# A graph network's dot product attention: VectorE's second weighing, fading, first product and reduction, and one TensorE sum, in another place of each batch

## The chip, the cores and the metric

The program runs on one core of one Trainium2 chip. The metric is the device time of one execution in microseconds. Three runs of the kernel before are shown, and one more execution was taken with the hardware profiler.

## The reference, cut to what matters

Four graph layers over the same 6250 nodes and 100000 edges follow each other, each with a residual and a layer norm. The change touches the third, a dot product attention with 8 heads of 32 channels:

```python
q = (h @ Wq + bq).reshape(n, HEADS, HEAD_DIM) * scaling
k = (h @ Wk + bk).reshape(n, HEADS, HEAD_DIM)
v = (h @ Wv + bv).reshape(n, HEADS, HEAD_DIM)
s = jnp.einsum('ehd,ehd->eh', q[row], k[col])
m = jax.ops.segment_max(s, row, num_segments=n)
p = jnp.exp(s - m[row])
denom = jax.ops.segment_sum(p, row, num_segments=n)
attn = p / denom[row]
out = jax.ops.segment_sum(attn[:, :, None] * v[col], row, num_segments=n)
```

## The kernel before

The edges are sorted by node into groups of 128 that belong to one window of 128 nodes each. Eight groups make a batch, and the pass `te` (one call of `attention_pass` with kind "dot") has 104 batches, written out one after the other on every engine. Each engine has its own function `step(t, j)`, called for t = 0, 1, 2 and so on. The order of the calls in it is the order of the engine's queue, set by hand. Engines wait for each other through counting semaphores. `b` and `n` name the two buffers of this batch and of its neighbour.

For a batch t the work is this, with the stage's line in the profile:

- GpSimd gathers keys and values of the eight groups by an indirect DMA each (L1310), three batches deep (`RING`). The gather of a pair waits until TensorE's sums have read the buffer (`s_summed`). Ahead of the gathers of batch t it weighs the third pair of batch t - 3 (`weigh_by_pool`, L1298).
- ScalarE makes one-hot matrices from the groups' places (L1517, L1519, L1525, L1531), the exponentials (L1489, `weights`), the fading factor (L1536) and weighs the fourth pair (L1507, `scale_last`).
- TensorE brings the queries of the nodes to the edges (`query`, L1344, four pairs into `te_ps_q`). VectorE multiplies them with the gathered keys (`multiply`, L1654, four products of two groups) and adds up the channels of a head (`reduce`, L1659, four times) into `te_joined`, the logits.
- The maximum over each node's edges is a scan: TensorE transposes the logits (`flat`, L1372), VectorE scans forward (`scan_forward`, L1669) and backward (`scan_back`, L1674), TensorE picks the ends (`ends`, L1380, L1381), VectorE scans the row of ends forward and backward (L1679, L1684) and takes how far the peak of the running window falls (`drop`, L1689), TensorE spreads both (`columns`, L1389, L1390), VectorE makes the peaks (`widen`, L1694, and `top`, L1699), TensorE transposes them (`back`, L1396), and VectorE subtracts them from the logits (`subtract`, L1707).
- A batch later, VectorE weighs two pairs of values with the exponentials (`weigh`, L1586: pair 0 is the first weighing, pair 1 the second). TensorE sums each group into its window (`sums`, L1365, groups 0 to 7, into four buffers `te_ps_u`). VectorE fades the accumulator (`fade_first`, L1621, accumulator times factor, both in SBUF) and adds the eight sums to it (`add`, L1611). An addition waits for the one before it, and sum k waits until buffer k % 4 has been added.

So VectorE's step t holds the products, reductions and scans of batch t, the weighings, the fading and additions 0 to 3 of batch t - 1, and additions 4 to 7 of batch t - 2. The first product of batch t + 1 is already in step t. The texts count from one: the second weighing is pair 1, the fourth product is `multiply(t, b, ring, 3)`, the eighth addition `add(..., 7, ...)`, the seventh sum `sums(t - 1, n, 6)`.

Of the kernel before, what the change touches and what calls it, by code (L numbers as in the profile page):

```python
# [1136 lines left out]
def attention_pass(nc, c, stage, order, tables, table, width, acc, Y, H, C, kind, node=None, value_c0=0, queries=None, early=None, beside=None):  # L1137
# [13 lines left out]
    RING = 3 if dot else 4  # L1151
# [11 lines left out]
    with ExitStack() as stack:  # L1163
# [59 lines left out]
        def lives(t):  # L1223
            return not isinstance(t, int) or 0 <= t < NBT
# [16 lines left out]
        with nc.Block() as block:  # L1241
# [81 lines left out]
            def _(pe):  # L1323
# [68 lines left out]
                def back(t, b):  # L1392
                    if not lives(t):
                        return
                    apart(pe, s_peak, t + 1, s_passed_pe)
                    pe.transpose(ps_r[:, 0:H9], peak[0:H9, :], c.ident[0:H9, 0:H9]).then_inc(s_back, 1)  # L1396
# [3 lines left out]
                def step(t, j):  # L1400
                    nonlocal windows_j
                    windows_j = j
                    b, n = j % 2, 1 - j % 2
                    if dot:
# [12 lines left out]
                        windows.ahead(t + 1, 0)  # L1417
                        columns(t, b)
                        sums(t - 1, n, 5)
                        sums(t - 1, n, 6)  # L1420
                        windows.ahead(t + 1, 1)
                        back(t, b)
                        windows.turn_over()
                    elif beside is not None:
                        u = t - LAG
# [143 lines left out]
            def _(dve):  # L1569
# [200 lines left out]
                def step(t, j):  # L1770
                    b, n, ring = j % 2, 1 - j % 2, t % RING
                    rp = (t - 1) % RING
# [3 lines left out]
                    if dot:  # L1776
                        if t == 0:
                            multiply(t, b, ring, 0)
                        reduce(t, b, 0)
                        multiply(t, b, ring, 1)  # L1780
                        windows.ahead(t + 1, 0)
                        add(t - 2, 4, -12, j)
                        reduce(t, b, 1)
                        weigh(t - 1, n, rp, 0)
                        multiply(t, b, ring, 2)
                        windows.ahead(t + 1, 1)
                        add(t - 2, 5, -11, j)
                        reduce(t, b, 2)
                        multiply(t, b, ring, 3)
                        add(t - 2, 6, -10, j)  # L1790
                        reduce(t, b, 3)
                        weigh(t - 1, n, rp, 1)
                        scan_forward(t, b)
                        add(t - 2, 7, -9, j)
                        scan_back(t, b)
                        fade_first(t - 1, n, -8, j)
                        add(t - 1, 0, -8, j)
                        row_scan_forward(t, b)
                        add(t - 1, 1, -7, j)
                        row_scan_back(t, b)  # L1800
                        drop(t, b)
                        add(t - 1, 2, -6, j)
                        add(t - 1, 3, -5, j)
                        widen(t, b)
                        top(t, b)
                        multiply(t + 1, n, (t + 1) % RING, 0)
                        subtract(t, b)
                        windows.turn_over()
                        return
                    else:  # L1810
                        if t == 0 or not gat:
                            sum_parts(t, b)
                        weigh(t - 1, n, rp, 0)
                        add(t - 2, 4, -12, j)
                        meet(t, b, ring)
                        add(t - 2, 5, -11, j)
                        weigh(t - 1, n, rp, 1)
                        leak(t, b)
                        add(t - 2, 6, -10, j)
                        if gat:  # L1820
                            join(t, b)
                        add(t - 2, 7, -9, j)
# [1191 lines left out]
```

## Time and profile before

| what | value |
|---|---|
| median of three runs | 8614.72 us (8607.03 to 8627.43) |
| profiled execution | 8613.59 us, its span 8611.9 us |
| mean granted TensorE clock over the span | 0.756 of full speed |
| busy share of the span: TensorE, VectorE, ScalarE, GpSimd | 69%, 67%, 53%, 69% |
| indirect gathers of all passes like this one (L1310) | 3328, 3276.4 us busy on GpSimd |
| additions to the accumulator in the pass (L1611) | 832, 0.42 us each |

The span has many stages with different limits, so the shares of the whole tell little about one pass. The dot product pass can be told in the trace by its tiles, whose names begin with `te_`; its products start between 4876.3 and 6218.5 us. A window view gives the busy time of each engine in one stretch. The timeline gives start and duration of each instruction, with the idle time of its engine ahead of it and what ended that in brackets. The granted clock is the share of TensorE's full 2.4 GHz, so 0.50 is 1.2 GHz.

### The profile page before, as it was taken

Reading aid. Unit: us, or ns where it says so; the run is one execution under the profiler, and the core shown is the slowest. Engines: PE = TensorE matmul, PEld = TensorE weight load, DVE = VectorE, ACT = ScalarE, POOL = GpSimd, SP = SyncE. Lnnn points to the kernel's source line nnn. Section 1 sums busy time; section 2 is a strip of 40 time slices with the busy share of each in tenths; the row PEclk is TensorE's granted clock in tenths of the full one; section 3 lists DMA queues with packets and bytes.
Section 4 is the critical chain, followed back from the end, with each engine's and each line's share of the span. In section 5 each row is a group of like instructions: output and inputs, shape, how many; then the busy total and the mean of one; then the engine's idle time right before and its main releaser. Section 6 shows DMA issues by size and latency. Waiting matters only on the chain. (4 is left out here: it accounts for less than half of the span.)

```text
span 8611.9 us, 140883 instructions
## 1 busy us (share of the span) xinstructions
PE 5941.2 (69%) x34499; PEld 4143.3 (48%) x34499; DVE 5774.1 (67%) x17044; ACT 4577.6 (53%) x14176; POOL 5951.2 (69%) x6036
## 2 busy tenths in 40 slices
PE   7777777777688888677776788888754444455555
PEld 5444545454555555444443455555553333444444
DVE  8998688888799898666666799999942222211114
ACT  7898533333377777433332477777753333333332
POOL 7898477777477776377773377776657777577774
PEclk9999867877588788777778899898975555555556
DMA  1333244444244433344443466666522222111111
GB/s 50 113 116 104 91 134 138 136 135 126 67 108 103 123 108 87 110 133 131 133 133 101 146 188 185 184 188 184 162 72 53 53 53 53 41 27 27 27 27 44
DMA packets 481994, 902.95 MB, mean 105 GB/s; under 512 B 145314, under 2 KB 254780, under 8 KB 480828
## 3 DMA queue, kind: packets, MB, share of 16 engines
q0 software_dynamic: 226304, 550.69, 24.0%
q1 hardware_dynamic: 254908, 343.24, 12.6%
q8 instruction: 319, 5.23, 0.3%
q14 instruction: 463, 3.79, 0.2%
HBM read 820.41 MB, written 73.07 MB: 104 GB/s over the span
## 5 line engine op out<-in xcount | busy, mean ns | idle before, releaser
L1310 POOL DMA_INDIRECT all_Y<-table,all_row x3328 | 3276.4, 984 | 1326.1 <-issue 899.8
L1944 POOL DMA_INDIRECT all_Y<-table,all_row x1664 | 1570.1, 944 | 551.5 <-issue 506.5
L1960 PE MATMUL g1e_ps_u<-all_Y,g1e_onehot 128*128 128x128 f32 x1664 | 428.7, 439 | 618.0 <-DMA all_Y<-table,all_row 449.7
L1365 PE MATMUL be_ps_u<-all_Y,be_onehot 128*128 128x258 f32 x1664 | 649.6, 540 | 255.9 <-DVE all_acc L1611 249.2
L1994 DVE TENSOR_TENSOR all_acc<-all_acc,g1e_ps_u 128x128 f32 x832 | 238.9, 287 | 821.5 <-PE g1e_ps_u L1960 715.4
L1994 DVE TENSOR_TENSOR all_acc<-all_acc,g2e_ps_u 128x64 f32 x832 | 183.6, 221 | 847.4 <-PE g2e_ps_u L1960 740.6
L1960 PE MATMUL g2e_ps_u<-all_Y,g2e_onehot 128*128 128x64 f32 x1664 | 384.9, 408 | 508.3 <-DMA all_Y<-table,all_row 477.3
L1960 PEld LDWEIGHTS g1e_ps_u<-all_Y,g1e_onehot 128*128 128x128 f32 x1664 | 370.4, 328 | 676.2 <-issue 349.5
L1365 PE MATMUL a1e_ps_u<-all_Y,a1e_onehot 128*128 128x264 f32 x1664 | 687.2, 540 | 8.9 <-DVE all_acc L1611 7.9
L1960 PEld LDWEIGHTS g2e_ps_u<-all_Y,g2e_onehot 128*128 128x128 f32 x1664 | 350.2, 311 | 578.1 <-DMA all_Y<-table,all_row 347.1
L1365 PE MATMUL te_ps_u<-all_Y,te_onehot 128*128 128x264 f32 x1664 | 563.9, 448 | 89.3 <-DVE all_Y L1586 66.8
L1365 PEld LDWEIGHTS be_ps_u<-all_Y,be_onehot 128*128 128x128 f32 x1664 | 384.2, 260 | 487.6 <-issue 349.5
L648 POOL TENSOR_SCALAR all_acc<-all_Y,all_acc 128x128 f16<-128x128 f16 x392 | 488.7, 1257 | 45.4 <-DVE all_acc L635 35.3
L1344 PE MATMUL te_ps_q<-all_X,te_turned 128*128 x1664 | 479.8, 427 | 53.0 <-DVE te_product L1654 44.2
L781 PE MATMUL a2e_rank_ps_p<-all_X 128*128 128x512 f16 (+1 forms) x1568 | 448.2, 435 | 0.1
L1977 ACT ACTIVATE g1e_onehot<-g1e_distance 128x1024 f32<-128x1024 f16 x104 | 109.9, 1057 | 636.4 <-PE g1e_ps_u L1960 636.2
L1977 ACT ACTIVATE g2e_onehot<-g2e_distance 128x1024 f32<-128x1024 f16 x104 | 109.9, 1057 | 630.0 <-PE g2e_ps_u L1960 629.9
L681 PE MATMUL rank_dst_ps_p<-all_acc 128*128 128x512 f16 (+1 forms) x1568 | 350.2, 345 | 105.5 <-POOL all_acc L648 105.4
L1507 ACT ACTIVATE all_Y<-all_Y 128x32 f32<-128x32 f32 x1664 | 412.4, 340 | 0.0
L743 DVE TENSOR_SCALAR all_X<-all_Y,all_acc 128x832 f16<-128x832 f16 x784 | 388.6, 496 | 35.2 <-PE a2e_rank_ps_p L781 35.1
L1365 PEld LDWEIGHTS te_ps_u<-all_Y,te_onehot 128*128 128x128 f32 x1664 | 307.7, 207 | 212.8 <-DVE all_Y L1586 118.3
L1365 PEld LDWEIGHTS a1e_ps_u<-all_Y,a1e_onehot 128*128 128x128 f32 x1664 | 366.1, 250 | 82.7 <-issue 14.6
(573 smaller groups left out, 16289.0 us busy)
## 6 DMA issues: line engine op xcount, KB each, us to landing
all_Y<-table,all_row POOLq DMA_INDIRECT x4992, 2.5
a1e_place_row<-places_dst SPq DMA_DIRECT2D x52, 512.0 KB
a2e_place_row<-places_dst SPq DMA_DIRECT2D x52, 512.0 KB
be_place_row<-places_src SPq DMA_DIRECT2D x52, 512.0 KB
te_place_row<-places_src SPq DMA_DIRECT2D x104, 256.0 KB, 4.5
all_Y<-lows_dst SPq DMA_DIRECT2D x98, 256.0 KB
all_Y<-codes_dst SPq DMA_DIRECT2D x98, 256.0 KB
all_acc<-lows_src SPq DMA_DIRECT2D x49, 512.0 KB
```

The source lines that it names most:

```text
L648: pool.tensor_scalar(self.row1[b][:, k, :], self.kept.half16, self.row[b][:, k:k + 1], self.kept.other_t[:, t * 8 + k:t * 8 + k + 1], ALU. ...
L681: last = pe.matmul(ps[:, 0:a1 - a0], self.row1[b][:, k, :], self.column1[b][:, k, a0:a1], start=first, stop=final)
L743: dve.tensor_scalar(self.column1[b][:, k, :], self.kept.lane16, self.column[b][:, k:k + 1], self.kept.other_t[:, t * 8 + k:t * 8 + k + 1], ...
L781: last = pe.matmul(ps[:, 0:a1 - a0], self.row1[b][:, k, :], self.column1[b][:, k, a0:a1], start=first, stop=final)
L1310: pool.indirect_dma_start(out=rows[:, r, k, :], out_offset=None, in_=table, in_offset=bass.IndirectOffsetOnAxis(ap=order.row[:, t * 8 + k: ...
L1344: last = pe.matmul(ps_q[pair % 2][:, j * HC:(j + 1) * HC], turned[b][:, k * P:(k + 1) * P], queries[:, bass.ds(windows.at(windows_j, chunk ...
L1365: pe.matmul(ps_u[k % 4][:, 0:R], onehot[b][:, k, :], rows[:, t % RING, k, WEIGHT0:value_c0 + HC] if dot else summand[:, b, k, :], start=Tr ...
L1507: last = act.activation(values[:, :, h], values[:, :, h], ACT.Copy, scale=rows[:, r, k, WEIGHT0 + h:WEIGHT0 + h + 1])
L1944: pool.indirect_dma_start(out=rows[:, r, k, :], out_offset=None, in_=table, in_offset=bass.IndirectOffsetOnAxis(ap=order.row[:, t * 8 + k: ...
L1960: last = pe.matmul(ps_u[u][:, k * width:(k + 1) * width], onehot[b][:, k, :], rows[:, r, k, :], start=True, stop=True)
L1977: act.activation(onehot[t % MARKS][:, :, :], distance[:, :, :], ACT.Relu, scale=-1.0, bias=1.0).then_inc(s_onehot, 1)
L1994: dve.tensor_tensor(mine, mine, ps_u[(t - 1) % AHEAD][:, k * width:(k + 1) * width], ALU.add).then_inc(s_added, 1)
```

## The change

VectorE's `step` for the dot product pass is written in another order, and in TensorE's `step` the seventh sum goes from ahead of the transposition of the peaks to behind it.

```diff
--- before.py
+++ after.py
@@ -1417,9 +1417,9 @@
                         windows.ahead(t + 1, 0)
                         columns(t, b)
                         sums(t - 1, n, 5)
-                        sums(t - 1, n, 6)
                         windows.ahead(t + 1, 1)
                         back(t, b)
+                        sums(t - 1, n, 6)
                         windows.turn_over()
                     elif beside is not None:
                         u = t - LAG
@@ -1776,7 +1776,7 @@
                     if dot:
                         if t == 0:
                             multiply(t, b, ring, 0)
-                        reduce(t, b, 0)
+                            reduce(t, b, 0)
                         multiply(t, b, ring, 1)
                         windows.ahead(t + 1, 0)
                         add(t - 2, 4, -12, j)
@@ -1786,24 +1786,25 @@
                         windows.ahead(t + 1, 1)
                         add(t - 2, 5, -11, j)
                         reduce(t, b, 2)
+                        weigh(t - 1, n, rp, 1)
                         multiply(t, b, ring, 3)
                         add(t - 2, 6, -10, j)
                         reduce(t, b, 3)
-                        weigh(t - 1, n, rp, 1)
+                        add(t - 2, 7, -9, j)
                         scan_forward(t, b)
-                        add(t - 2, 7, -9, j)
+                        fade_first(t - 1, n, -8, j)
                         scan_back(t, b)
-                        fade_first(t - 1, n, -8, j)
                         add(t - 1, 0, -8, j)
                         row_scan_forward(t, b)
                         add(t - 1, 1, -7, j)
                         row_scan_back(t, b)
+                        add(t - 1, 2, -6, j)
                         drop(t, b)
-                        add(t - 1, 2, -6, j)
+                        multiply(t + 1, n, (t + 1) % RING, 0)
                         add(t - 1, 3, -5, j)
                         widen(t, b)
                         top(t, b)
-                        multiply(t + 1, n, (t + 1) % RING, 0)
+                        reduce(t + 1, n, 0)
                         subtract(t, b)
                         windows.turn_over()
                         return
```

The first place is VectorE from the third reduction of a batch to its backward scan. `te_joined` are the logits, `all_Y` the gathered rows (L1586 the weighing), `te_ps_u` the sums; an ISA or TENSOR_LOAD row sets a register with a window's address, and the scans are listed as SCALAR_TENSOR_TENSOR. Before:

```order
L1659 TENSOR_REDUCE te_joined0<-te_product0 128x8x2
L1654 TENSOR_TENSOR te_product1<-te_ps_q1,all_Y 128x512
L1611 ISA
L1611 TENSOR_TENSOR all_acc<-all_acc,te_ps_u2 128x264
L1659 TENSOR_REDUCE te_joined0<-te_product1 128x8x2
L1586 TENSOR_TENSOR all_Y<-all_Y 128x2x256
L1669 SCALAR_TENSOR_TENSOR te_forward<-te_flags0,te_ps_l 72x128
L1611 ISA
L1611 TENSOR_TENSOR all_acc<-all_acc,te_ps_u3 128x264
L1674 SCALAR_TENSOR_TENSOR all_Y<-te_flags0,te_forward 72x128
L1621 ISA
L1621 TENSOR_TENSOR all_acc<-all_acc,te_fade1 128x264
```

After:

```order
L1659 TENSOR_REDUCE te_joined0<-te_product0 128x8x2
L1586 TENSOR_TENSOR all_Y<-all_Y 128x2x256
L1654 TENSOR_TENSOR te_product1<-te_ps_q1,all_Y 128x512
L1611 ISA
L1611 TENSOR_TENSOR all_acc<-all_acc,te_ps_u2 128x264
L1659 TENSOR_REDUCE te_joined0<-te_product1 128x8x2
L1611 ISA
L1611 TENSOR_TENSOR all_acc<-all_acc,te_ps_u3 128x264
L1669 SCALAR_TENSOR_TENSOR te_forward<-te_flags0,te_ps_l 72x128
L1621 ISA
L1621 TENSOR_TENSOR all_acc<-all_acc,te_fade1 128x264
L1674 SCALAR_TENSOR_TENSOR all_Y<-te_flags0,te_forward 72x128
```

The second weighing (L1586) has gone from behind the fourth reduction to ahead of the fourth product, the eighth addition (`te_ps_u3`) ahead of the forward scan, and the fading (L1621) ahead of the backward scan (L1674).

The second place is VectorE from the row's backward scan (L1684) to the first reduction of the next batch (L1659). Before:

```order
L1684 SCALAR_TENSOR_TENSOR te_row_peak0<-te_turns0,te_row_forward 1x144
L1689 TENSOR_TENSOR te_fall<-te_row_peak1,te_row_peak0 1x8
L1611 ISA
L1611 TENSOR_TENSOR all_acc<-all_acc,te_ps_u2 128x264
L1611 ISA
L1611 TENSOR_TENSOR all_acc<-all_acc,te_ps_u3 128x264
L1694 SCALAR_TENSOR_TENSOR all_Y<-te_flags0,te_ps_r,all_Y 72x128
L1699 SCALAR_TENSOR_TENSOR all_Y<-te_flags0,te_ps_r,all_Y 72x128
L1654 TENSOR_TENSOR te_product0<-te_ps_q0,all_Y 128x512
L1707 TENSOR_TENSOR te_argument0<-te_joined0,te_ps_r 128x64
L1659 TENSOR_REDUCE te_joined1<-te_product0 128x8x2
```

After:

```order
L1684 SCALAR_TENSOR_TENSOR te_row_peak0<-te_turns0,te_row_forward 1x144
L1611 ISA
L1611 TENSOR_TENSOR all_acc<-all_acc,te_ps_u2 128x264
L1689 TENSOR_TENSOR te_fall<-te_row_peak1,te_row_peak0 1x8
L1654 TENSOR_TENSOR te_product0<-te_ps_q0,all_Y 128x512
L1611 ISA
L1611 TENSOR_TENSOR all_acc<-all_acc,te_ps_u3 128x264
L1694 SCALAR_TENSOR_TENSOR all_Y<-te_flags0,te_ps_r,all_Y 72x128
L1699 SCALAR_TENSOR_TENSOR all_Y<-te_flags0,te_ps_r,all_Y 72x128
L1659 TENSOR_REDUCE te_joined1<-te_product0 128x8x2
L1707 TENSOR_TENSOR te_argument0<-te_joined0,te_ps_r 128x64
L1654 TENSOR_TENSOR te_product1<-te_ps_q1,all_Y 128x512
```

The third addition (`te_ps_u2`) now stands ahead of the fall (L1689), the next batch's first product (L1654) between fall and fourth addition, and its reduction (L1659) ahead of the subtraction (L1707).

The third place is TensorE from the fourth and fifth sums of a batch to the next queries. Before:

```order
L1365 MATMUL te_ps_u<-all_Y,te_onehot 128x264 x2
L1110 TENSOR_LOAD all_window
L1389 MATMUL te_ps_r<-all_ones,te_row_peak 72x1 x2
L1390 MATMUL te_ps_l<-te_fall,te_onehot 128x8
L1365 MATMUL te_ps_u<-all_Y,te_onehot 128x264 x2
L1110 TENSOR_LOAD all_window
L1396 MATMUL te_ps_r<-all_ident,all_Y 128x72
L1344 ISA
```

After:

```order
L1365 MATMUL te_ps_u<-all_Y,te_onehot 128x264 x2
L1110 TENSOR_LOAD all_window
L1389 MATMUL te_ps_r<-all_ones,te_row_peak 72x1 x2
L1390 MATMUL te_ps_l<-te_fall,te_onehot 128x8
L1365 MATMUL te_ps_u<-all_Y,te_onehot 128x264
L1110 TENSOR_LOAD all_window
L1396 MATMUL te_ps_r<-all_ident,all_Y 128x72
L1365 MATMUL te_ps_u<-all_Y,te_onehot 128x264
L1344 ISA
```

One of the two sums (L1365) that stood between the columns (L1389, L1390) and the transposition of the peaks (L1396) now follows the transposition.

## Rows read from the trace of the kernel before

**Rows 1.** Windows: us; busy PE, PEld, DVE, ACT, POOL; granted clock, DMA share, GB/s.
```profile
4883.03:6220.87 1337.84, 1102.91 (x4718) 756.00 (x4718) 1245.41 (x2771) 1043.94 (x3178) 939.24 (x918) 0.91 0.63 185
5470.00:5505.00 35.00, 30.21 (x112) 21.26 (x112) 31.02 (x65) 24.89 (x72) 22.57 (x23) 0.80 0.62 173
5617.40:5620.80 3.40, 3.40 (x10) 2.66 (x9) 3.40 (x8) 3.30 (x6) 1.85 (x3) 0.50 0.78 210
```

**Rows 2.** Timeline of VectorE: the pass's first and last forward scan, of 104.
```profile
4883.03 0.42 DVE L1669 TENSOR_TENSOR_SCAN te_forward<-te_flags,te_ps_l 72x128 f32<-72x128 bf16 x1 [0.87 <-PE te_ps_l L1372]
...
6220.87 0.41 DVE L1669 TENSOR_TENSOR_SCAN te_forward<-te_flags,te_ps_l 72x128 f32<-72x128 bf16 x1
```

**Rows 3.** Groups by line, VectorE, whole pass (busy us, mean ns, idle before).
```profile
L1586 DVE TENSOR_TENSOR all_Y<-all_Y 128x512 f32<-128x512 f32 x206 | 176.3, 856 | 15.0
```

**Rows 4.** Waits over the pass: us in total, times, longest.
```profile
PE te_ps_u L1365 <- DVE all_Y L1586: 64.3, 156, 1.5
...
DVE all_acc L1611 <- DVE all_acc L1611: 21.4, 96, 0.6
...
DVE te_argument L1707 <- PE te_ps_r L1396: 17.2, 23, 0.8
```

**Rows 5.** Timeline of a clean batch (start, duration us), from its backward scan.
```profile
5599.52 0.41 DVE L1674 TENSOR_TENSOR_SCAN all_Y<-te_flags,te_forward 72x128 f32<-72x128 bf16 x1
...
5599.85 0.40 DVE L1621 TENSOR_TENSOR all_acc<-all_acc,te_fade 128x264 f32 x1
...
5600.56 0.20 PE L1381 MATMUL te_ps_r<-te_row_peak,all_ones 1*1 1x8 f32 x2
...
5600.69 1.16 PE L1365 MATMUL te_ps_u<-all_Y,te_onehot 128*128 128x264 f32 x4
...
5600.80 0.44 DVE L1679 TENSOR_TENSOR_SCAN te_row_forward<-te_turns,te_ps_r 1x144 f32<-1x144 f32 x1
...
5601.49 0.44 DVE L1684 TENSOR_TENSOR_SCAN te_row_peak<-te_turns,te_row_forward 1x144 f32<-1x144 f32 x1
...
5601.96 0.16 DVE L1689 TENSOR_TENSOR te_fall<-te_row_peak 1x8 f32<-1x8 f32 x1
...
5602.15 0.43 DVE L1611 TENSOR_TENSOR all_acc<-all_acc,te_ps_u 128x264 f32 x1
...
5602.68 0.36 PE L1390 MATMUL te_ps_l<-te_fall,te_onehot 1*128 1x8 f32 x2
...
5602.79 0.43 DVE L1611 TENSOR_TENSOR all_acc<-all_acc,te_ps_u 128x264 f32 x1 [0.21 <-DVE all_acc L1611]
...
5603.52 0.35 DVE L1699 SCALAR_TENSOR_TENSOR all_Y<-te_flags,te_ps_r,all_Y 72x128 f32<-72x128 bf16 x1
...
5604.02 0.25 PE L1396 MATMUL te_ps_r<-all_ident,all_Y 72*128 72x72 f32 x1
...
5604.72 1.13 PE L1344 MATMUL te_ps_q<-all_X,te_turned 128*128 x4 [0.45 <-DVE te_product L1654]
```

**Rows 6.** Timeline of the same clean batch, its end.
```profile
5609.43 1.28 POOL L1298 TENSOR_TENSOR all_Y<-all_Y 128x512 f32<-128x512 f32 x1
...
5609.71 0.68 DVE L1659 TENSOR_REDUCE te_joined<-te_product 128x16 f32<-128x512 f32 x1
...
5610.53 0.74 DVE L1586 TENSOR_TENSOR all_Y<-all_Y 128x512 f32<-128x512 f32 x1
...
5610.74 0.27 PE L1372 MATMUL te_ps_l<-all_ident,te_joined 128*72 128x128 f32 x1
```

**Rows 7.** Timeline of the batch after it, which meets half clock.
```profile
5617.04 1.75 PE L1344 MATMUL te_ps_q<-all_X,te_turned 128*128 x4 [0.45 <-DVE te_product L1654]
...
5621.89 1.89 PE L1344 MATMUL te_ps_q<-all_X,te_turned 128*128 x8
...
5622.67 1.28 POOL L1298 TENSOR_TENSOR all_Y<-all_Y 128x512 f32<-128x512 f32 x1
...
5623.04 1.47 DVE L1586 TENSOR_TENSOR all_Y<-all_Y 128x512 f32<-128x512 f32 x1
```

## Prediction

> **What bounds the kernel now.** I took the windows view first, for the dot product pass alone, since nothing else is touched. Between the first and the last forward scan of the pass lie 1337.84 us [rows 1, 2], 103 batch lengths, so 12.99 us for a batch. VectorE is busy for 1245 of those 1338 us (93%), TensorE for 1103 (82%), ScalarE for 1044, GpSimd for 939 [rows 1]. That says VectorE bounds it, but two more things are in the same rows: the granted clock is 0.91 over the pass and 0.80 in a stretch of long batches, and where it is 0.50, between 5617.4 and 5620.8 us, TensorE is busy all the time. Counting the starts of the forward scans between those two rows [rows 2], 52 batches take 12.35 us on average, 30 take 13.29 and 21 take 14.14. The first kind saw the full clock (2.4 GHz), the others one or two stretches at half (1.2 GHz). So I need two sums, for a batch at full clock and for one that meets half clock, and the shares of the two.
>
> I then went through one clean batch in the timeline, with times from the start of the backward scan, at 5599.52 us [rows 5, 6]. The places where VectorE does not run back to back:
> - Neighbours overlap by 0.08 us (a scan of 0.41 us, the next start after 0.33), unless the next one needs the one before.
> - The forward row scan begins at 1.28, 0.04 after TensorE's last product for the ends finishes (1.24). The fading and one addition lie in that time.
> - The fourth addition starts 0.21 us after the third has ended, since it waits for it; 96 such waits make 21.4 us [rows 4].
> - The second weighing, at 11.01, takes 0.74 us instead of the first one's 0.68. In the slow batch it takes 1.47 [rows 7]. GpSimd's weighing ends at 5610.71 and 5623.95, and the second weighing of VectorE ends 0.56 us after it both times, at 5611.27 and 5624.51. Reductions and products beside it (5609.71: 0.68 us) are not lengthened. Over the pass a weighing takes 856 ns on average [rows 3]: with the first of each pair at 0.68, the second has 1.03, so 0.35 us a batch are lost to GpSimd.
> - The subtraction waits for TensorE's transposition of the peaks, 17.2 us in 23 times [rows 4]: 0.17 us a batch, all in batches with half clock.
>
> The Trainium skill (SBUF — State Buffer, section "Who interferes with whom") states that a VectorE instruction with two SBUF inputs and a GpSimd instruction that reads SBUF exclude each other, the one that starts later being held. The trace agrees, by the 0.56 us twice over.
>
> **The change, part by part.** No instruction is added or removed on any engine; SP and GpSimd keep their order.
>
> *Second weighing ahead of the fourth product.* It starts at 8.86 instead of 11.01 (the steps are summed below). GpSimd's weighing starts 9.9 after the backward scan (5609.43 less 5599.52 [rows 6]), and its start hangs on gathers that TensorE releases, which do not come sooner. So the weighing is over at 9.54 and the two no longer meet: minus 0.05 in a clean batch, minus 0.7 to 0.8 in a slow one. Bounds, should they still meet: 0 and 1.28, the whole of GpSimd's. I take no meeting, since 0.36 us lie between.
>
> *What it no longer covers.* The forward scan needs the transposition of the logits, which ends 1.30 us after the last reduction starts (5609.71 to 5611.01 [rows 6]). The reduction (with the wait for its own end) takes 0.82 up to the next start, and only the eighth addition, 0.33, now stands between: 1.15, so the scan waits, plus 0.18.
>
> *Fading before the backward scan.* The row scan still cannot start before 1.28, as TensorE's answer to the backward scan takes that long. The fading leaves that shadow and VectorE idles there for 0.6 us instead. Plus 0.33. This is the dearest part of the change. Below nothing it can't be, since the ends are already waited for; above, it would be 0.40, the fading's whole length. I take the start-to-start figure.
>
> *Third addition, fall, product, fourth addition.* The fall no longer follows the row scan directly (0.47 becomes 0.36), and the fourth addition no longer waits for the third (0.64 becomes 0.35): minus 0.40. The fall starts at 2.68 instead of 2.44. TensorE's columns end 1.08 after it [rows 5], at 3.76, and the widening is due at 3.80, so no wait, with 0.04 to spare; I keep plus 0.1 as its upper bound.
>
> *First reduction of the next batch ahead of the subtraction, peaks ahead of a sum.* The reduction takes the product's place between peak and subtraction, 0.60 us. The peak starts at 4.18, its transposition ends 0.75 later (5603.52 to 5604.27 [rows 5]), at 4.93; the subtraction is due at 5.05. Nothing in a clean batch. In a slow one the transposition no longer stands behind the seventh sum, whose matmuls take about 1.1 us then, and of the 0.17 us a batch most goes.
>
> Sum for a clean batch: plus 0.33, plus 0.18, minus 0.05, minus 0.40 is plus 0.06 on 12.32: **12.38 us**, with the columns' bound 12.48.
>
> *A batch with half clock.* Here the gain is taken back by TensorE. In the slow batch [rows 7] the third pair of queries starts at 5617.04 and the last of the next batch's queries ends at 5623.78, 6.74 us on, almost without a gap. Before, the transposition of the logits behind it (11.78) was hidden by the port wait. Now the seventh sum stands ahead of that chain: it starts when the peaks are transposed, at 4.93, takes 0.58 (half of 1.16 for two [rows 5]) and the chain ends at 12.25. Transposition of the logits 0.3, forward scan, fading, backward scan 0.65: **13.2 us**, where 13.29 stood. GpSimd's weighing ends by 12.4 there and the fading is due at 12.9, so they pass each other. A batch of 14.14 followed on one in which TensorE stood idle behind the blocked weighing (64.3 us in 156 waits [rows 4]); that wait goes, and I expect few of them.
>
> **What decides: the share of batches with half clock.** In the clean batch TensorE is little used from 1.2 to 5.2: two sums (1.16 us), columns, two more sums of the same length, transposition, and a pause up to the queries at 5.20 [rows 5]. In the slow batch the clock fell about 0.4 us after that stretch, at 5617.4 [rows 1, 7]. The changed order makes this lull thinner: the columns come 0.24 later, one sum instead of two follows them, the next waits for the peaks until 4.93. Between 2.33 and 5.2 there are then some 0.85 us of sums instead of 1.16. So I expect the clock to fall more often, not less. Before, 51 of 103 batches met half clock. With 55%, few of them twice: 45% at 12.38, 50% at 13.2, 5% at 14.1 is 12.88 us, 0.11 less than 12.99. Times 103 that is 11 us. The profiled execution took 8613.59 us (span 8611.9), 1 us below the median of 8614.72; 8614 less 11 is about **8602 us**. Break-even is at (12.99 less 12.38) over (13.2 less 12.38), 74% of batches, if none is of the long kind.
>
> The Trainium skill (TensorE: Matmul & The Clock Gate, section "What's actually happening") states that the clock follows how busy the engine was just before. The trace agrees, 0.50 right behind the lull; the rule speaks against this change and is the rival on the slow side below.
>
> **Rivals.**
> - *Faster: the clock falls no more often.* For it: the queries behind the lull no longer wait for a product, and TensorE's idle time at the blocked weighing goes. 60% at 12.38 and 40% at 13.2 is 12.71, minus 0.28 times 103, minus 29 us: 8585. If every batch were clean: minus 63 us, 8551.
> - *Slower: the thinned lull drops the clock in nearly every batch.* The place is the stretch between columns and queries, the price 0.82 us for each batch beyond 74%. For it: the lull was already thin enough for half of the batches, and it loses a quarter of its work. All at 13.2: plus 0.21 times 103, 8636; with a fifth of them at 14.1 it is 13.38, 8654. Against it: shorter batches, and no wait at the third sum.
> - *The port moves.* The fading multiplies two SBUF operands as well and is due at 12.05, 0.64 after GpSimd's weighing ends (11.4). If gathers come later by more than that (they wait for the eighth sum, which now ends about 0.4 later), the fading is held, by up to 1.28. At 0.3 us in every second batch the gain is gone and more: 8618.
> - That the change does nothing is excluded: the order of both engines differs in every batch.
>
> **Numbers.** My forecast has 0.42, the faster rival 0.28, the slower one 0.24, the port 0.06. A measurement of this kernel tells some 0.2%, 17 us, from no change, so 8597 and 8632 are the borders. Of my forecast's 0.42 I give 0.09 to the faster side (a share of half clock near 48%), 0.03 to the slower; of the port's, 0.02 to no change and 0.04 to slower. Faster 0.37, same 0.32, slower 0.31. The forecast alone would reach from 8585 to 8620. Both signs hold much, so the range takes in most of both rivals: 8558 to 8648.
>
> **What would show it.** In the profile after: the second weighing at 0.68 (mean of L1586 near 680 ns, not 856); the row scan waiting about 0.5 us for TensorE in each batch, some 55 us in the pass, a wait of 1 us before; the forward scan waiting some 0.1 to 0.2; the fourth addition's wait of 21.4 us gone; the subtraction's 17.2 us nearly gone; clean batches at 12.4. The granted clock of the pass, 0.91 before, should be 0.88 to 0.91; below 0.87 the slower rival holds, at 0.93 or more the faster one. I am wrong in the base if clean batches are not within 0.1 of 12.38, and wrong in the balance if slow ones are not near 13.2.

## The result, and the profile after

| | before | after |
|---|---|---|
| median of 20 runs | 8615.38 us (8598.4 to 8627.43) | 8628.94 us (8620.85 to 8643.46) |
| ratio | | 1.0016, 95% interval 1.001 to 1.0022 |
| profiled execution | 8613.59 us | 8639.42 us, its span 8637.7 |
| first to last forward scan of the pass | 1337.84 us | 1343.36 us |
| a batch | 12.99 us | 13.04 us |
| mean granted clock in the pass | 0.91 | 0.89 |

The change made the kernel 13.6 us slower. I had forecast about 13 us less than before. In the two profiled executions the pass differs by 5.5 us only. What lies outside the pass took 7275.8 us in the profile of before, 7277.1 us in that of one experiment below, and 7285 to 7298 us in those of the changed kernel and of the other eleven, none of which touch it. So the profiled execution of before was short outside the pass, and its pass may then be one of the longer ones. How much its length varies from one execution to the next was not measured. The mean granted clock over a whole execution was 0.744 to 0.750 in the 20 of the changed kernel, and 0.751 to 0.758 in those of the kernel before that ran beside the experiments. So the lower clock is no accident of the two executions with a profile.

The windows view of the changed kernel, with the columns of [rows 1]: the whole pass, a stretch of a long batch, and a clean batch.

```profile
4897.51:6240.87 1343.36, 1100.56 (x4719) 789.92 (x4720) 1207.18 (x2772) 1047.49 (x3181) 949.98 (x918) 0.89 0.63 184
5473.50:5480.30 6.80, 6.57 (x19) 5.16 (x20) 5.91 (x13) 3.58 (x7) 3.88 (x4) 0.50 0.56 162
5707.90:5720.50 12.60, 9.87 (x46) 6.64 (x46) 11.66 (x29) 9.93 (x31) 9.68 (x10) 1.00 0.66 189
```

VectorE has 38 us less to do than in [rows 1] and the pass is no shorter. In the long batch the clock is at half for 6.8 us on end, and TensorE is busy for 6.57 of them. In the clean batch it is 1.00.

Counted by the granted clock, the 103 batches of either pass fall into three kinds: full clock throughout, one short stretch at half (as in the third line of [rows 1]), and one long stretch (as in the second line here).

| batches, and their mean length | before | after |
|---|---|---|
| full clock throughout | 53, 12.39 us | 39, 12.61 us |
| a short stretch at half | 33, 13.35 us | 39, 12.96 us |
| a long stretch at half | 17, 14.15 us | 25, 13.85 us |

The batches with half clock became shorter, and there are more of them, 64 against 50. Most batches at full clock take one and the same time, 12.31 us before and 12.55 us after; these are the clean ones of the text.

The groups of VectorE over the pass, second weighing and first together in the first row, then the row's forward scan and the fading:

```profile
L1586 DVE TENSOR_TENSOR all_Y<-all_Y 128x512 f32<-128x512 f32 x206 | 143.8, 698 | 0.0
...
L1679 DVE TENSOR_TENSOR_SCAN te_row_forward<-te_turns,te_ps_r 1x144 f32<-1x144 f32 x103 | 45.5, 442 | 56.3 <-PE te_ps_r L1381 56.3
...
L1621 DVE TENSOR_TENSOR all_acc<-all_acc,te_fade 128x264 f32 x102 | 43.3, 425 | 0.5 <-issue 0.3
```

The port wait is gone, as forecast: 698 ns for a weighing, where [rows 3] had 856. The row scan now waits 56.3 us, forecast as 55. The waits over the pass, answering to [rows 4]:

```profile
PE te_ps_r L1380 <- DVE all_Y L1674: 102.6, 103, 1.7
PE te_ps_r L1389 <- DVE te_fall L1689: 87.7, 103, 1.5
...
DVE te_row_forward L1679 <- PE te_ps_r L1381: 56.3, 103, 0.9
...
DVE all_acc L1611 <- DVE te_joined L1659: 34.2, 102, 0.7
...
DVE te_forward L1669 <- PE te_ps_l L1372: 12.6, 38, 1.6
...
DVE te_product L1654 <- PE te_ps_q L1344: 11.6, 31, 0.8
...
DVE all_Y L1694 <- PE te_ps_l L1390: 11.5, 27, 0.8
...
PE te_ps_u L1365 <- DVE all_Y L1586: 0.3, 1, 0.3
```

The fourth addition's wait (21.4 us), the subtraction's (17.2 us) and TensorE's behind the weighing (64.3, now 0.3) are gone. In their place stand the row scan, the addition behind the last reduction (34.2), the forward scan (12.6), products that wait for queries (11.6) and the widening (11.5). TensorE's own waits for VectorE have grown, ahead of the ends (L1380) from 54.7 to 102.6 us and ahead of the columns (L1389) from 53.5 to 87.7. The kernel before:

```profile
PE te_ps_r L1380 <- DVE all_Y L1674: 54.7, 103, 1.3
PE te_ps_r L1389 <- DVE te_fall L1689: 53.5, 92, 1.5
```

The timeline of a clean batch of the changed kernel, from its backward scan to the next one:

```profile
5707.94 0.41 DVE L1674 TENSOR_TENSOR_SCAN all_Y<-te_flags,te_forward 72x128 f32<-72x128 bf16 x1
...
5709.23 0.44 DVE L1679 TENSOR_TENSOR_SCAN te_row_forward<-te_turns,te_ps_r 1x144 f32<-1x144 f32 x1 [0.55 <-PE te_ps_r L1381]
...
5710.60 0.21 DVE L1689 TENSOR_TENSOR te_fall<-te_row_peak 1x8 f32<-1x8 f32 x1
...
5711.38 0.36 PE L1390 MATMUL te_ps_l<-te_fall,te_onehot 1*128 1x8 f32 x2
...
5711.67 0.71 PE L1365 MATMUL te_ps_u<-all_Y,te_onehot 128*128 128x264 f32 x2
...
5711.78 0.41 DVE L1694 SCALAR_TENSOR_TENSOR all_Y<-te_flags,te_ps_r,all_Y 72x128 f32<-72x128 bf16 x1
...
5712.22 0.35 DVE L1699 SCALAR_TENSOR_TENSOR all_Y<-te_flags,te_ps_r,all_Y 72x128 f32<-72x128 bf16 x1
...
5718.42 0.68 DVE L1659 TENSOR_REDUCE te_joined<-te_product 128x16 f32<-128x512 f32 x1
...
5719.42 0.43 DVE L1611 TENSOR_TENSOR all_acc<-all_acc,te_ps_u 128x264 f32 x1 [0.32 <-DVE te_joined L1659]
...
5719.45 0.27 PE L1372 MATMUL te_ps_l<-all_ident,te_joined 128*72 128x128 f32 x1
...
5719.83 0.42 DVE L1669 TENSOR_TENSOR_SCAN te_forward<-te_flags,te_ps_l 72x128 f32<-72x128 bf16 x1
...
5720.49 0.42 DVE L1674 TENSOR_TENSOR_SCAN all_Y<-te_flags,te_forward 72x128 f32<-72x128 bf16 x1
```

Read against [rows 5, 6]: the row scan starts 1.29 after the backward scan, with 0.55 us idle ahead of it, and the fall 2.66 after it. The columns end at 5711.74, 1.14 behind the fall, where it was 1.08. The widening starts at 3.84, takes 0.41 instead of 0.35 us, and the peak follows 0.44 behind it and not 0.38, at 4.28, where I had 4.18. Only one sum (two matmuls, x2) stands between the columns and the peaks. The reduction at 5718.42 is followed by the addition at 5719.42, 1.00 later, not by a weighing 0.82 later; the forward scan starts 1.41 after the reduction, where I had 1.34. From backward scan to backward scan it is 12.55 us.

### The profile page after: what moved, and what is told of

Read it like the earlier page. It is cut to its first block and busy times, and to the rows that moved or that the text cites. A ratio compares the mean times of both kernels' runs of the same rounds, so it can differ in the third digit from the quotient of the medians.

```text
span 8637.7 us, 140883 instructions
## 1 busy us (share of the span) xinstructions
PE 5964.9 (69%) x34499; PEld 4192.6 (49%) x34499; DVE 5737.5 (66%) x17044; ACT 4581.8 (53%) x14176; POOL 5991.8 (69%) x6036
## 3 DMA queue, kind: packets, MB, share of 16 engines
q1 hardware_dynamic: 254908, 343.24, 12.6%
## 5 line engine op out<-in xcount | busy, mean ns | idle before, releaser
L1365 PE MATMUL be_ps_u<-all_Y,be_onehot 128*128 128x258 f32 x1664 | 651.4, 541 | 257.4 <-DVE all_acc L1611 250.7
L1365 PE MATMUL a1e_ps_u<-all_Y,a1e_onehot 128*128 128x264 f32 x1664 | 699.8, 548 | 7.4 <-DVE all_acc L1611 6.1
L1365 PEld LDWEIGHTS be_ps_u<-all_Y,be_onehot 128*128 128x128 f32 x1664 | 385.2, 261 | 489.1 <-issue 349.8
L1365 PE MATMUL te_ps_u<-all_Y,te_onehot 128*128 128x264 f32 x1664 | 585.7, 457 | 13.6 <-DVE all_acc L1611 11.7
L1344 PE MATMUL te_ps_q<-all_X,te_turned 128*128 x1664 | 498.8, 434 | 33.4 <-DVE te_product L1654 22.6
L1344 PEld LDWEIGHTS te_ps_q<-all_X,te_turned 128*128 128x128 f32 x1664 | 367.6, 224 | 128.6 <-issue 57.5
L1365 PEld LDWEIGHTS a1e_ps_u<-all_Y,a1e_onehot 128*128 128x128 f32 x1664 | 373.2, 255 | 80.8 <-issue 11.4
```

What stands on the lines that cost most here:

```text
L1344: last = pe.matmul(ps_q[pair % 2][:, j * HC:(j + 1) * HC], turned[b][:, k * P:(k + 1) * P], queries[:, bass.ds(windows.at(windows_j, chunk ...
L1365: pe.matmul(ps_u[k % 4][:, 0:R], onehot[b][:, k, :], rows[:, t % RING, k, WEIGHT0:value_c0 + HC] if dot else summand[:, b, k, :], start=Tr ...
```

## The experiments

Two theories stood against each other. **Theory C**: the share of batches that meet half clock decides, and the change thinned TensorE's lull between columns and queries. **Theory S**: VectorE's new in-order waits decide. All times are medians, the ratio is to the kernel before, run beside each; the batch is the length of the pass by the forward scans over 103, the clock is that of the pass, both from one profiled execution. The kernel before itself took 8615 us beside the first four runs and 8622 to 8626 us beside the others, so a difference of medians from two groups of runs is uncertain by some 10 us; the ratios leave that out.

| run | us | ratio (95%) | batch us | clock |
|---|---|---|---|---|
| after | 8628.9 | 1.0016 (1.001 to 1.0022) | 13.04 | 0.89 |
| sum_ahead | 8648.6 | 1.0038 (1.0026 to 1.005) | 13.19 | 0.89 |
| fade_behind | 8648.4 | 1.0037 (1.0024 to 1.005) | 13.19 | 0.83 |
| weigh_only | 8643.4 | 1.0032 (1.002 to 1.0044) | 13.21 | 0.91 |
| no_self_wait | 8634.2 | 1.0019 (1.001 to 1.0027) | 13.05 | 0.88 |
| products_back | 8667.5 | 1.0057 (1.0043 to 1.007) | 13.37 | 0.83 |
| fill_after | 8585.9 | 0.9963 (0.9949 to 0.9976) | 12.62 | 1.00 |
| fill_fade | 8564.3 | 0.9936 (0.9923 to 0.995) | 12.41 | 1.00 |
| fill_before | 8585.3 | 0.9962 (0.9948 to 0.9975) | 12.55 | 1.00 |
| fill_columns | 8593.5 | 0.9963 (0.9949 to 0.9977) | 12.66 | 0.99 |
| fill_elsewhere | 8686.9 | 1.0077 (1.0063 to 1.009) | 13.63 | 0.91 |
| reordered | 8559.5 | 0.9925 (0.9911 to 0.9938) | 12.36 | 1.00 |
| reordered2 | 8520.0 | 0.9883 (0.9867 to 0.99) | 11.94 | 1.00 |

### The seventh sum back ahead of the peaks

```diff
 sums(t - 1, n, 5)
+sums(t - 1, n, 6)
 windows.ahead(t + 1, 1)
 back(t, b)
-sums(t - 1, n, 6)
```

> The change with the seventh sum put back ahead of the transposition of the peaks. Theory C (the clock): moving this sum thinned TensorE's work between columns and queries, so the granted clock of the pass fell from 0.91 to 0.89; with the sum back the clock is 0.90 or more, long batches (13.8 us) are rarer, and the time is 5 to 10 us under the changed kernel's. Theory S (stalls of VectorE): what the change lost is in the clean batch, 12.55 us where 12.38 was worked out; here the transposition stands behind 0.6 us more of TensorE, the subtraction waits 0.1 to 0.2 us for it, clean batches take 12.65 to 12.75 and the time is 5 to 15 us above the changed kernel's, whatever the clock.

20 us above the changed kernel, the sign that theory S has, a little more than its 5 to 15, and not by its mechanism in the clean batch: that stayed at 12.55 us. The subtraction waits for the peaks again:

```profile
DVE te_argument L1707 <- PE te_ps_r L1396: 43.5, 57, 0.8
```

That is 43.5 us in 57 times over the pass, where the changed kernel has none. Batches with a short stretch at half clock take 13.39 us here and 12.96 in the changed kernel. So moving this sum was right, and it is worth 20 us once the reduction stands where it does. The clock did not rise: 0.89 in both, with 59 stretches at half against 64. Theory C was wrong about this sum.

### The fading back behind the backward scan

```diff
 scan_forward(t, b)
-fade_first(t - 1, n, -8, j)
 scan_back(t, b)
+fade_first(t - 1, n, -8, j)
 add(t - 1, 0, -8, j)
```

> The change with the fading put back behind the backward scan. Theory S: the fading then fills the 0.55 us in which VectorE waits for the ends in each batch (56.3 us in the pass), and the forward and backward scan stand side by side, which costs about 0.1 for the one waiting on the other. Clean batches 12.25 to 12.4 us, the wait of the row scan near 0, and since TensorE's chain also runs through the two scans, slow batches gain as well: 15 to 30 us under the changed kernel, 5 to 15 under the one before. Theory C: TensorE's pauses shift, batches become shorter but more of them meet half clock, clock 0.88 or less, and no more than 8 us are gained.

Clean batches fell to 12.35 us, within theory S's 12.25 to 12.4, and still the kernel got 19 us slower than the changed one. Its pass:

```profile
4891.90:6250.51 1358.61, 1155.50 (x4719) 849.58 (x4720) 1228.26 (x2773) 1050.18 (x3177) 940.04 (x918) 0.83 0.64 182
```

The clock is 0.83. Of the 103 lengths between forward scans 57 are near 13.68 us, against 26 of this long kind (13.86) in the changed kernel. The clean batch became 0.2 us cheaper, 78 batches met half clock, and more than half of all did so over a long stretch. This is the run that theory S cannot explain.

### The weighing alone

```diff
 reduce(t, b, 2)
+weigh(t - 1, n, rp, 1)
 multiply(t, b, ring, 3)
 add(t - 2, 6, -10, j)
 reduce(t, b, 3)
-weigh(t - 1, n, rp, 1)
+add(t - 2, 7, -9, j)
 scan_forward(t, b)
-add(t - 2, 7, -9, j)
 scan_back(t, b)
```

> The kernel before with only this of the change: second weighing ahead of the fourth product, eighth addition ahead of the forward scan. Theory P (the port is what the change is worth): the mean of a weighing falls from 856 to about 690 ns, 0.35 us a batch are gained, 20 to 36 us under the kernel before. Theory S: the weighing also covered the reduction's wait for its own end and TensorE's transposition of the logits; without it the last reduction to the forward scan takes about 1.4 us, and the two scans side by side wait for each other, so a clean batch takes about 12.65 instead of 12.32 and eats the port's gain: within 10 us of the kernel before.

A weighing takes 684 ns here, so the port wait is gone, and the kernel is 28 us slower. A clean batch takes 12.66 us as theory S worked out (12.65); but the cost is larger than its 10 us, and 64 batches met half clock, against 50 in the kernel before. This part of the change thus costs time by itself: the weighing had covered the wait behind the last reduction and the transposition of the logits, 0.34 us in every batch, for a port wait that met 0.35 us on average.

### TensorE waits for the reductions' own semaphore

```diff
-apart(pe, s_joined, t + 1, s_passed_pe)
+apart(pe, s_logit if dot else s_joined, t * 4 + 4 if dot else t + 1, s_passed_pe)
...
-if pair == 3:
-    dve.wait_ge(s_logit, t * 4 + 4)
-    dve.sem_inc(s_joined, 1)
```

> The change, with TensorE waiting for the four reductions' own semaphore, so that VectorE no longer waits for the end of its fourth reduction and then signals. Theory S: from the last reduction's start to the eighth addition's it is 0.60 instead of 1.00 us, the forward scan then waits for TensorE's transposition, which starts 0.1 to 0.2 sooner; a clean batch takes 12.3 to 12.4, 10 to 25 us under the changed kernel. Rival: the transposition ends no sooner, the wait only moves from the addition to the forward scan, clean batches stay at 12.5 to 12.55, within 5 us of the changed kernel.

The rival held. The addition follows the reduction after 0.60 us, and the wait has moved on to the forward scan, 52.5 us in 103 times:

```profile
DVE te_forward L1666 <- PE te_ps_l L1372: 52.5, 103, 0.9
```

The transposition ended hardly sooner: a clean batch takes 12.49 us, and the time can't be told from the changed kernel's.

### Products and fall back

```diff
-    reduce(t, b, 0)
+reduce(t, b, 0)
...
-add(t - 1, 2, -6, j)
 drop(t, b)
-multiply(t + 1, n, (t + 1) % RING, 0)
+add(t - 1, 2, -6, j)
 add(t - 1, 3, -5, j)
 widen(t, b)
 top(t, b)
-reduce(t + 1, n, 0)
+multiply(t + 1, n, (t + 1) % RING, 0)
 subtract(t, b)
```

> The changed kernel with the first product behind the peaks, its reduction behind the subtraction, and the third addition behind the fall, as before. By the sums of the prediction this part was worth 0.40 us in a clean batch, less 0.1 for the columns' wait: clean batches 12.85 us instead of 12.55, 20 to 35 us above the changed kernel. Theory C adds that the fall comes 0.2 us sooner and the lull is fuller, so fewer batches meet half clock (clock 0.90 or more) and only 0 to 15 us are lost.

A clean batch takes 12.87 us, 0.32 more, as worked out. The kernel is 39 us slower than the changed one by the medians and 35 by the ratios. The 0.32 us make 33 us if every batch bears them, and the clock fell to 0.83 as well, with 78 batches at half clock; the two were not told apart. So this part is worth 35 to 39 us to the change, and theory C had the sign of its effect on the clock wrong here too: the fall came 0.2 us sooner, yet more batches met half clock.

### TensorE kept busy in the lull

`keep_busy(t, k, count)` is `count` matmuls of the identity by ones, 128 columns, into the buffer that sum k overwrites next; `wait(pe, s_added, (t - 1) * 8 + (k - 3))` ahead of them makes sure that it is free.

```diff
 def ends(t, b):
+    keep_busy(t, 3, 2)
...
 def columns(t, b):
+    keep_busy(t, 5, 2)
     apart(pe, s_fall, t + 1, s_passed_pe)
...
 def back(t, b):
+    keep_busy(t, 6, 1)
     apart(pe, s_peak, t + 1, s_passed_pe)
```

This was put into the changed kernel, into the one with the fading behind, and into the one before (there with 7 in place of 6).

> The changed kernel with five small extra matmuls a batch on TensorE (identity by ones, 128 columns, results overwritten), two ahead of the ends, two ahead of the columns, one ahead of the transposition of the peaks, where it waits for VectorE. Theory C (the clock): with the lull filled the granted clock of the pass rises from 0.89 to 0.97 or more and nearly all batches take 12.55 us instead of 13.04 on average, 35 to 50 us under the changed kernel. Theory S: the time is set by VectorE's and TensorE's own order; more work on TensorE can only lengthen the slow batches, 0 to 20 us more.

> The changed kernel with the fading behind the backward scan, and the same five extra matmuls. Theory C: without them clean batches took 12.35 us but most of the batches met half clock (granted clock of the kernel 0.739) and 33 us were lost against the kernel before; with them nearly all batches are clean, 12.35 to 12.4 us: 70 to 85 us under the run without them, 35 to 55 under the kernel before. Theory S: the fading's old place is bad for another reason, and the run stays within 10 us of the one without the extra matmuls.

> The kernel before with the same five extra matmuls. Theory C: clock 0.97 or more, no batches of 14.1 us and few of 13.3, mean 12.35 to 12.5 us, 50 to 65 us under the kernel before. If the port wait (0.35 us a batch) came from the port alone and not from half clock delaying GpSimd's gathers, it stays at 0.3 us and the gain is 20 to 35 us. Theory S: within 10 us of the kernel before or slower.

All three gained as theory C has it, and the first two in its size: 43 us under the changed kernel, 84 us under the run with the fading behind. The third is 36 us under the kernel before, where 50 to 65 were forecast: clean batches there take 12.45 us with the extras, not 12.31. The clock is 1.00 in all three, and one or two batches still meet half clock. The pass of the second:

```profile
4888.69:6166.42 1277.73, 1127.08 (x5749) 834.88 (x5748) 1216.55 (x2773) 1044.32 (x3181) 957.94 (x918) 1.00 0.67 194
```

TensorE has 1030 matmuls more in it, is busy for 28 us less, since hardly any of them runs at half clock, and the pass is 81 us shorter than without the extras. Weighings in the kernel before, with the extras:

```profile
L1596 DVE TENSOR_TENSOR all_Y<-all_Y 128x512 f32<-128x512 f32 x206 | 151.2, 734 | 15.0
```

734 ns instead of 856: with the first of a pair at 0.68, the second takes 0.79, 0.11 over. So most of the port wait that I had counted as the change's gain (0.35 us) came with the half clock. That it did so by making GpSimd's gathers late is argued, not shown.

With the clock full, changed kernel and kernel before are level, 8585.9 and 8585.3 us. The two passes with extras still differ by 7.9 us in their profiles (1300.1 and 1292.1 us), and five runs tell the medians apart to some 10 us only. So filling the pauses gives back 43 us to the one and 36 to the other, and how the 13.6 us divide between more half clock and a dearer clean batch is not settled.

### Which lull, and only the lull?

`fill_columns` is the changed kernel with only the two matmuls ahead of the columns. `fill_elsewhere` has none of the three places, but five matmuls ahead of a batch's first sum, where `keep_busy` counts the additions from the batch that the sums belong to:

```diff
 def sums(t, b, k):
+    if k == 0:
+        keep_busy(t, 0, 5)
```

> The changed kernel with only the two extra matmuls ahead of the columns, between the fifth and the sixth sum of a batch. If the stretch that this change thinned (columns to queries) is the one where the clock falls, these two do most of what the five did: clock 0.95 or more, mean batch under 12.8 us, 20 to 40 us under the changed kernel. If the pause ahead of the ends counts as much, about half of it: clock 0.91 to 0.94, 8 to 25 us under the changed kernel.

> The changed kernel with the same five extra matmuls a batch, but ahead of a batch's first sum, where TensorE has work queued, and not in the lull. Theory C (the lull is what lets the clock fall, not the amount of work in a batch): the granted clock stays at 0.89 or lower, and the time rises by the length of the extras in every batch in which TensorE is late, 20 to 120 us above the changed kernel. Rival A (any additional work keeps the clock): the clock rises to 0.95 or more and the time falls by 20 us or more.

The pass of the first, then of the second:

```profile
4898.78:6202.63 1303.85, 1065.18 (x5131) 743.48 (x5132) 1199.08 (x2773) 1044.10 (x3181) 953.24 (x918) 0.99 0.65 190
```

```profile
4884.27:6287.66 1403.39, 1176.19 (x5749) 902.84 (x5750) 1205.92 (x2773) 1049.04 (x3179) 925.41 (x918) 0.91 0.61 176
```

Two matmuls ahead of the columns do nearly what five did: 0.99, and 35 us under the changed kernel. Five where TensorE has work queued cost 58 us by the medians and 53 by the ratios. The clock is 0.91 with them, a little over the 0.89 or less that theory C gave: 71 batches meet half clock, more than the 64 of the changed kernel, but only 2 of them over a long stretch. So the place of the extra work decides, and not its amount.

The pause ahead of the columns begins 2.3 us after the backward scan, and in it TensorE waits for the fall. In 24 of the 25 long batches of the changed kernel the clock falls within it, and in 54 of 59 and 52 of 62 in the two kernels whose clock is 0.83, `fade_behind` and `products_back`. In none of the 17 of the kernel before does it: there TensorE was at the ends or the sums behind them when the clock fell, but for one. Here is TensorE in the long batch of the windows above, whose clock fell at 5473.5:

```profile
5471.74 1.16 PE L1365 MATMUL te_ps_u<-all_Y,te_onehot 128*128 128x264 f32 x4
5473.73 0.61 PE L1389 MATMUL te_ps_r<-all_ones,te_row_peak 1*72 1x1 f32 x4 [0.83 <-DVE te_fall L1689]
```

Filling this pause is enough. Whether filling only the one ahead of the ends, which the change lengthened more, would have done as well was not tried.

### A version that beats both

On top of the changed kernel, with the five extra matmuls and TensorE waiting for the reductions' own semaphore (a batch's second product is now made in the step before, as the first one already was):

```diff
 reduce(t, b, 3)
-add(t - 2, 7, -9, j)
+multiply(t + 1, n, (t + 1) % RING, 0)
 scan_forward(t, b)
-fade_first(t - 1, n, -8, j)
+add(t - 2, 7, -9, j)
 scan_back(t, b)
+fade_first(t - 1, n, -8, j)
...
 drop(t, b)
-multiply(t + 1, n, (t + 1) % RING, 0)
+reduce(t + 1, n, 0)
 add(t - 1, 3, -5, j)
 widen(t, b)
 top(t, b)
-reduce(t + 1, n, 0)
+multiply(t + 1, n, (t + 1) % RING, 1)
 subtract(t, b)
```

> A version built on what was found: five extra matmuls, TensorE waits for the reductions' own semaphore, and VectorE's order is r3, next batch's first product, forward scan, eighth addition, backward scan, fading, additions 0 to 2 around the row scans, fall, next batch's first reduction, fourth addition, peaks, next batch's second product, subtraction. No instruction needs the one right ahead of it except in the row scan. Theory S, at full clock: of the 12.35 us of the run with fading behind and extras, 0.40 behind the last reduction, 0.12 between the scans and 0.10 ahead of the peaks go: 11.8 to 12.05 us a batch, 30 to 55 us under that run (8564). Rival: TensorE (10.3 us of work and 1.2 of extras) and GpSimd (11.8 us for its gathers and its weighing) do not let the batch get under 12.2, and 0 to 20 us are gained.

It stayed at 12.34 us, 5 us under `fill_fade`; the rival seemed right. But 0.50 us between subtraction and fifth addition pointed to one place. In the last run the load stands elsewhere, and one extra matmul ahead of the ends is left out:

```diff
-windows.ahead(t + 1, 0)
-add(t - 2, 4, -12, j)
 reduce(t, b, 1)
+windows.ahead(t + 1, 0)
 weigh(t - 1, n, rp, 0)
+add(t - 2, 4, -12, j)
```

> The reordered version, whose batch stayed at 12.34 us, with the load of the windows' numbers and the fifth addition behind the first weighing, and one extra matmul less ahead of the ends. In the last run subtraction to fifth addition took 0.50 us where a subtraction is followed after 0.13 elsewhere, and the load stood between them. Theory L (the load is what the addition waited for): the 0.37 goes, and with 0.06 for the ends a batch takes 11.9 to 12.0 us, 30 to 45 us under the last run. Rival T (TensorE's sums are what it waited for, as the profile has it, or TensorE and GpSimd as a whole are the bound): the wait comes back in front of another addition or product, 12.25 us or more, under 10 us gained.

```profile
4893.97:6123.69 1229.72, 1096.63 (x5543) 814.21 (x5542) 1198.81 (x2770) 1042.97 (x3179) 908.75 (x918) 1.00 0.69 201
```

8520 us, 1.2% under the kernel before. A batch takes 11.9 us, all 103 of them between 11.7 and 12.6. Theory L held in its size; that the addition waited for the load was not shown apart from its new place in the order and from the matmul left out.

## Why the prediction was wrong

- *What bounds the pass, and that two kinds of batches must be summed*: right, and the part that carried most.
- *Second weighing off the port*: right in the profile (698 ns), mis-sized in worth. The 0.7 to 0.8 us of a slow batch came with the half clock. With the clock full, 0.11 us of port wait is left in the kernel before. The rule cited from the Trainium skill (SBUF — State Buffer, "Who interferes with whom"), that a VectorE instruction with two SBUF inputs and a GpSimd instruction that reads SBUF exclude each other, holds here: the trace after agrees by the weighings that are no longer held.
- *Clean batch, 12.38*: 12.55, outside the 0.1 that I had allowed. The row scan (1.29), fading, additions and the fall (2.66, where I had 2.68) are as forecast. The peak comes 0.10 later, which I had as an upper bound with nothing in the sum, and behind the last reduction the forward scan comes 0.07 later.
- *Slow batch, 13.2*: 12.91, 44 of them by length (12.96 for the 39 with a short stretch at half clock). TensorE's chain gets shorter with the transposition at once behind the peaks, and I had it too long: with the seventh sum back ahead of it such a batch takes 13.39.
- *Share of half clock*: this is the step that failed. Forecast were 45% clean, 50% slow, 5% long, because the long kind was put down to TensorE's idle time behind the blocked weighing. That idle time is gone (64.3 us, now 0.3) and still 26 of 103 batches are long (13.86 us). Measured shares by length of 32, 43 and 25% with their lengths give 13.04 us. Of the 0.16 us above my 12.88, the long ones alone make 0.19 (20% more of them, 0.95 us dearer than a slow one), clean batches 0.08, their smaller share 0.04, and the cheaper slow ones give 0.15 back. By the granted clock 64 batches met half clock (62%), where I had 55%, and 25 of them over a long stretch.
- *Where the clock falls*: right that the change would make it fall more (0.89 from 0.91), and that the place is between backward scan and queries. Of the parts that I named there, the seventh sum behind the peaks left the clock as it was; two small matmuls in the time in which TensorE waits for the fall, which comes later, brought it back. In 24 of the 25 long batches the clock falls just there. Why moving the fading or the products shifted the share so far (0.83) is not settled. That the clock falls at other points of the batch when its length changes is argued from the timelines, and no run tests it by itself.
- *Rivals*: none gave 8629. The slow one had the mechanism, and 8636 for all batches at 13.2. The break-even that I gave, 74% of batches, assumed no long ones; with slow batches at 12.91, no share of them alone would have reached 12.99, and it is the long ones that put the mean above it. The port did move a little: a fading takes 425 ns on average instead of 400 and the longest 1.15 us, some 3 us over the pass, far less than that rival's price.

The Trainium skill (TensorE: Matmul & The Clock Gate, "What's actually happening"), by which the clock follows how busy TensorE has been, was cited as what speaks against the change. The trace after and the runs with extras agree with it: 0.50 behind the pause, 0.99 with two small matmuls in it.

## What to carry to other kernels

When a pass has batches of two or three lengths, look up the granted clock of each kind before costing any stall: waits seen in the slow kind may be effects of the clock. Fill TensorE's pause with throw-away matmuls first (35 to 84 us here), and choose the order of the other engines afterwards, at full clock, where a difference in the order shows in the time: the fading's 0.2 us a batch gave 22 us there. And before moving an instruction away from a wait, write down what it covered: moving the weighing uncovered 0.34 us and, with the clock full, saved 0.11.

## What was not expected of the hardware

- An order that is 0.2 us a batch cheaper at full clock made the kernel 19 us slower (`fade_behind`), with 78 batches at half clock instead of 64; with five extra matmuls a batch the same order is 84 us faster.
- Which order is better depends on the clock: with the pause filled the fading belongs behind the backward scan (8564 against 8586 us), without it ahead of it (8648 against 8629).
- Two small matmuls a batch in the pause ahead of the columns gave 0.99, and five in a busy stretch 0.91.
